# Rows of B from DRAM scratch, both decays in PSUM, and a quarter of the C products on GpSimd

**Profiler page.** One profiled execution on the slowest core, in us unless ns is written; L12 is line 12 of the kernel. 1 busy time (PEld: TensorE's weight loads), 2 busy tenths in 40 slices (PEclk: granted clock), 3 DMA queues, 4 the chain that ended last, 5 costly groups with the idle time before them and its releaser, 6 DMA issues. The chain is left out here.

```text
span 793.5 us, 6498 instructions; the slowest of 8 cores (788.3 to 793.5 us)
## 1 busy us (share of the span) xinstructions
PE 598.4 (75%) x2311; PEld 254.0 (32%) x2311; DVE 638.2 (80%) x619; ACT 416.1 (52%) x451; POOL 434.1 (55%) x163
## 2 busy tenths in 40 slices
PE   5886657666586898666855765677898989889897
PEld 2342112112122333321211221222467854323454
DVE  0689999999999757999999999996345264598745
ACT  3657444454454266665434445442125564599952
POOL 0237999869999411779997699993104210000000
PEclk9787999789979699789799899998697989999999
DMA  9341210211000003031021020000000000000000
GB/s 270 104 118 27 53 26 1 53 26 39 15 0 1 0 0 80 0 76 31 0 53 26 1 53 0 1 0 0 1 0 1 1 2 0 1 1 1 1 1 7
DMA packets 5215, 21.29 MB, mean 27 GB/s; under 512 B 928, under 2 KB 1312, under 8 KB 4928
## 3 DMA queue, kind: packets, MB, share of 16 engines
q1 hardware_dynamic: 5184, 20.89, 10.4%
HBM read 8.17 MB, written 0.13 MB: 10 GB/s over the span
## 5 line engine op out<-in xcount | busy, mean ns | idle before, releaser
L1159 PE MATMUL P_y<-prod,shared_weights 128*64 128x512 f32 x544 | 172.1, 724 | 74.1 <-DVE prod L873 74.0
L426 POOL TENSOR_TENSOR spare<-soft,spare 128x1024 f32<-128x1024 f32 x60 | 184.6, 3097 | 22.9 <-ACT spare L573 22.9
L583 ACT ACTIVATE P_m<-lqhk,A_neg 128x1024 f32<-128x1024 f32 x64 | 71.6, 1119 | 110.2 <-DVE state L863 71.9
L426 POOL TENSOR_TENSOR nrm<-soft,spare 128x1024 f32<-128x1024 f32 x32 | 117.4, 3668 | 0.0
L1159 PE MATMUL P_c<-parts,pick_bc 64*128 64x512 f32 x128 | 51.3, 483 | 73.3 <-DVE prod L873 68.7
L426 POOL TENSOR_TENSOR fourth<-soft,spare 128x1024 f32<-128x1024 f32 x32 | 77.3, 2416 | 50.0 <-ACT spare L573 47.8
L573 ACT COPY spare<-P_b 128x1024 f32<-128x1024 f32 x64 | 64.7, 1011 | 73.9 <-PE P_b L1159 68.1
L873 DVE TENSOR_TENSOR prod<-state,P_c 128x1024 f32<-128x1024 f32 x84 | 99.9, 1189 | 0.1
L583 ACT ACTIVATE fourth<-delta,A_neg 128x1024 f32<-128x1024 f32 x64 | 73.5, 1149 | 28.1 <-DVE state L863 15.1
L1159 PEld LDWEIGHTS P_y<-prod,shared_weights 128*64 128x64 f32 x544 | 31.5, 152 | 168.6 <-DVE prod L873 131.1
L1159 PEld LDWEIGHTS P_c<-parts,pick_bc 64*128 64x128 f32 x128 | 20.9, 204 | 133.0 <-DVE prod L873 127.8
(11 more groups left out here) (328 smaller groups left out, 1051.3 us busy)
## 6 DMA issues: line engine op xcount, KB each, us to landing
soft<-soft SPq DMA_DIRECT2D x24, 256.0 KB, 2.9
lqhk<-delta SPq DMA_DIRECT2D x16, 256.0 KB, 3.7
shared_weights<-in_shared_w SPq DMA_DIRECT2D x1, 3892.0 KB, 22.8
delta<-delta SPq DMA_DIRECT2D x8, 256.0 KB, 4.4
entry_weights<-in_entry_w SPq DMA_DIRECT2D x2, 961.0 KB, 5.7
delta<-in_pick_w SPq DMA_DIRECT2D x1, 1024.0 KB, 11.7
pick<-in_select_w SPq DMA_DIRECT2D x1, 384.0 KB, 13.4
shared_weights<-in_shared_w SPq DMA_DIRECT2D x1, 289.0 KB, 3.7
```

Source lines behind the costliest of these rows:

```text
L426: nc.gpsimd.tensor_tensor(drives_of[n % 4], (du_high if dh else du_low)[:, kk % 2, :], b_all[:, pair % 2, :], ALU.mult).then_inc(drive_out ...
L583: nc.scalar.activation(decays[dh], step_high[:, kk, :] if dh else step_low[:, kk % 2, :], ACT.Exp, scale=A_neg[:, t, at:at + 1]).then_inc( ...
L1159: return nc.tensor.matmul(out[:, part], lhsT, rhs[:, part], start=start, stop=stop)
```

**Old kernel.**

| what | before |
|---|---|
| time, median of 3 executions | 793.34 us |
| the profiled execution, its own time | 795.5 us |
| its span in the profile | 793.5 us |
| VectorE (DVE) busy | 638.2 us, 80% |
| GpSimd (POOL) busy | 434.1 us, 55% |
| ScalarE (ACT) busy | 416.1 us, 52% |
| TensorE (PE) busy | 598.4 us, 75% |
| between 80 and 130 us: DVE busy | 50.0 of 50 us |
| between 80 and 130 us: POOL busy | 50.0 of 50 us |
| between 80 and 130 us: ACT busy | 24.0 of 50 us |

**Task.**

```python
def _selective_scan(u, delta, A, Bm, Cm, D):       # per image: 4 directions k, 128 channels, N = 16 states, L = 1024
    def step(h, inp):
        ut, dt, bt, ct = inp
        dA = jnp.exp(dt[..., None] * A)                              # the decay
        h = dA * h + dt[..., None] * bt[:, :, None, :] * ut[..., None]   # the drive: delta * u * B
        y = jnp.sum(h * ct[:, :, None, :], axis=-1)                  # the C product, summed over states
        return (h, y)
...
def _vss_block(...):          # run twice, with weights of its own
    # layer norm, in_proj, 3x3 depthwise convolution, silu -> x_row, x_col (its transpose)
    x_dbl = jnp.einsum('bkdl,kcd->bkcl', xs, x_proj_w)
    dts, Bs, Cs = jnp.split(x_dbl, [DT_RANK, DT_RANK + D_STATE], axis=2)
    delta = jax.nn.softplus(dts + dt_proj_b[None, :, :, None])
    out_y = _selective_scan(xs, delta, A, Bs, Cs, Ds.reshape(K, D_INNER))
    # the four directions added, layer norm, gate by silu(z), out_proj, residual
```

**Patch.**

- B: ScalarE copies 32 rows of B of two directions to SBUF, one DMA writes them to scratch in DRAM, and for each pair two DMAs of 64 partitions (256 KB each) broadcast the pair's rows from there into one of three slots. The matmuls and ScalarE's copies for B are gone.
- Decays: the upper unit's decay goes to P_b in PSUM, which B left; only a block's last decay is in SBUF.
- Ring: scans write into a ring of six buffers, and the C product is formed in place. Scan n waits until unit n - 6 is folded.
- GpSimd forms the products of pairs 1, 5, 9, ... (8 of 32, 16 of 64 units a block): ScalarE copies that pair's C rows from P_c to SBUF, and GpSimd multiplies after the drives of the pair two further on. TensorE folds such a pair after the next one.
- At the block's ends: the second block's weights have buffers of their own and are loaded and prepared in the first block ahead of its scan; the matmuls of the residual stand before the last folds.

```diff
--- before.py
+++ after.py
+RING = 6
+POOL_PAIRS = tuple(range(1, PAIRS, 4))
...
+        b_rows = sb("b_rows", [128, L])
+        b_store = nc.dram_tensor("b_store", (LAYERS, 2, 2 * NS, L), F32, kind="Internal").ap()
...
+        b_slots = spare[:, 0, :], spare[:, 1, :], fourth[:, 3, :]
+        c_copy = fourth[:, 0, :]
...
-        states = state[:, 0, :], state[:, 1, :], fourth[:, 0, :]
-        decays = P_m[:], fourth[:, 3, :]
+        ring = [prod4[:, i, :] for i in range(4)] + [state[:, i, :] for i in range(2)]
+        decays, last_decay = (P_m[:], P_b[:]), fourth[:, 3, :]
...
+                def store_b(c):
+                    sp.wait_ge(b_copied.sem, b_copied.at(t, c + 1))
+                    rows = slice(64 + 32 * c, 96 + 32 * c)
+                    sp.dma_start(b_store[t, c], b_rows[rows]).then_inc(b_written.sem, 16)
+
+                def load_b(j):
+
+                    pair, (kk, m) = t * PAIRS + j, divmod(j, MS)
+                    row = NS * (kk % 2) + m
+                    if m == 0 and kk % 2 == 0:
+                        sp.wait_ge(b_written.sem, b_written.at(t, 16 * (kk // 2 + 1)))
+                    if pair >= 3:
+                        sp.wait_ge(*driven(2 * pair - 5))
+                    for q, rows in enumerate((lower, upper)):
+                        state_row = b_store[t, kk // 2, row + q * MS, :]
+                        sp.dma_start(b_slots[pair % 3][rows], state_row.unsqueeze(0).broadcast_to([DH, L])).then_inc(
+                            b_slot_in[pair % 3].sem, 16)
...
+                store_b(0)
+                spread_steps(0)
+                load_b(0)
+                spread_du(0)
+                spread_upper(0)
+                load_b(1)
+                store_b(1)
+                load_b(2)
+                for j in range(3, PAIRS):
+                    load_b(j)
+                    kk, m = divmod(j, MS)
+                    if m == MS - 1 and kk + 1 < KD:
+                        spread_steps(kk + 1)
...
-                        pool.wait_ge(b_out.sem, pair + 1)
                         if pair % PAIRS == 0:
                             continue
+                        pool.wait_ge(*b_in(pair))
...
-                                                    b_all[:, pair % 2, :], ALU.mult).then_inc(drive_out.sem, 1)
+                                                    b_slots[pair % 3], ALU.mult).then_inc(drive_out.sem, 1)
+                        if pair % PAIRS - 2 in POOL_PAIRS:
+                            times_c_pool(pair - 2)
+
+                def times_c_pool(pair):
+
+                    pool.wait_ge(c_copied.sem, by_pool(pair))
+                    pool.wait_ge(scanned.sem, 2 * pair + 2)
+                    for n in (2 * pair, 2 * pair + 1):
+                        last = nc.gpsimd.tensor_tensor(ring[n % RING], ring[n % RING], c_copy, ALU.mult)
+                    last.then_inc(pool_multiplied.sem, 1)
...
+                def take_b_rows(c, P):
+
+                    act.wait_ge(proj_mm.sem, proj_mm.at(t, c + 1))
+                    if t:
+                        act.wait_ge(b_written.sem, b_written.at(t - 1, 16 * (c + 1)))
+                    nc.scalar.copy(b_rows[64 + 32 * c:96 + 32 * c], P[64:96]).then_inc(b_copied.sem, 1)
+
+                take_b_rows(0, P_b)
+                nc.scalar.copy(parts[0:64, 0, :], P_b[0:64]).then_inc(part_row.sem, 1)
+                take_step(1)
+                take_b_rows(1, P_y)
+                take_step(2)
...
-                def take_b(pair):
-                    act.wait_ge(b_mm.sem, pair + 1)
-                    if pair >= 2:
-                        act.wait_ge(*driven(2 * pair - 3))
-                    nc.scalar.copy(b_all[:, pair % 2, :], P_b[:]).then_inc(b_out.sem, 1)
+                def copy_c(pair):
+
+                    act.wait_ge(c_mm.sem, pair + 1)
+                    if by_pool(pair) > 1:
+                        act.wait_ge(pool_multiplied.sem, by_pool(pair) - 1)
+                    nc.scalar.copy(c_copy, P_c[:]).then_inc(c_copied.sem, 1)
...
+                    to = decays[dh]
+                    if n % UNITS == 1:
+                        act.wait_ge(part_two.sem, part_two.at(t, 1))
+                    if n % UNITS == UNITS - 1:
+                        to = last_decay
+                        act.wait_ge(*driven(n - 4))
+                    nc.scalar.activation(to, step_high[:, kk, :] if dh else step_low[:, kk % 2, :], ACT.Exp,
...
-                        if 0 < kk * MS + m < PAIRS - 1:
-                            take_b(first + kk * MS + m + 1)
+                        if kk * MS + m - 1 in POOL_PAIRS:
+                            copy_c(first + kk * MS + m - 1)
                         decay_of(kk, m, 1)
...
-                    i = n % 2
                     dve.wait_ge(exp_out.sem, n + 1)
                     dve.wait_ge(*driven(n))
-                    if n >= 3:
-                        dve.wait_ge(multiplied.sem, n - 2)
+                    if n >= RING:
+                        dve.wait_ge(summed.sem, folded_units((n - RING) // 2))
+                    decay = last_decay if n % UNITS == UNITS - 1 else decays[n % 2]
                     nc.vector.tensor_tensor_scan(
-                        states[n % 3][:, back], decays[i][:, back], drives_of[n % 4][:, back], 0.0,
+                        ring[n % RING][:, back], decay[:, back], drives_of[n % 4][:, back], 0.0,
                         ALU.mult, ALU.add).then_inc(scanned.sem, 1)
 
                 def times_c(n):
 
                     dve.wait_ge(scanned.sem, n + 1)
                     dve.wait_ge(c_mm.sem, n // 2 + 1)
-                    if n >= 4:
-                        dve.wait_ge(summed.sem, n - 3)
-                    nc.vector.tensor_tensor(prod4[:, n % 4, :], states[n % 3], P_c[:],
-                                            ALU.mult).then_inc(multiplied.sem, 1)
+                    nc.vector.tensor_tensor(ring[n % RING], ring[n % RING], P_c[:], ALU.mult).then_inc(multiplied.sem, 1)
 
                 first, end = t * UNITS, (t + 1) * UNITS
                 for n in range(first, end):
                     kk, i = divmod(n - first, 2 * MS)
                     scan(slice(None, None, -1) if ORDER[kk] >= 2 else slice(None), n)
-                    if n > first:
+                    if n > first and (n - 1 - first) // 2 not in POOL_PAIRS:
                         times_c(n - 1)
...
+                def spread_c(pair):
+
+                    j = pair - t * PAIRS
+                    kk, m = divmod(j, MS)
+                    if j and j - 1 in POOL_PAIRS:
+                        pe.wait_ge(c_copied.sem, by_pool(pair - 1))
+                    elif j:
+                        pe.wait_ge(multiplied.sem, by_vector(2 * pair - 1))
+                    product(P_c, pick_bc[0:64, MS * (kk % 2) + m, :], parts[0:64, kk // 2, :]).then_inc(c_mm.sem, 1)
...
+                for pair in range(first, end - 1):
+                    j = pair - first
+                    spread_c(pair + 1)
...
+                    if j not in POOL_PAIRS:
+                        pe.wait_ge(multiplied.sem, by_vector(2 * pair + 1))
+                        add_up(pair, 0)
+                        add_up(pair, 1)
+                    if j in SKIP_PAIRS:
+                        add_skipped(SKIP_PAIRS.index(j))
+                    elif j + 1 != 2 * MS and pair + 2 < end:
+                        hold_pace()
+                    if j - 1 in POOL_PAIRS:
+                        pe.wait_ge(pool_multiplied.sem, by_pool(pair - 1))
+                        add_up(pair - 1, 0)
+                        add_up(pair - 1, 1)
```

More of the change, by code:

```diff
@@ L49, with by_vector, by_pool, fold_order @@
 BLOCKS = (1, 3, 2, 0)
+RING = 6
+POOL_PAIRS = tuple(range(1, PAIRS, 4))
+def by_vector(n):
+    t, i = divmod(n + 1, UNITS)
+    full = sum(2 for j in range(PAIRS) if j not in POOL_PAIRS)
+    return t * full + sum(1 for k in range(i) if k // 2 not in POOL_PAIRS)
+def by_pool(pair):
+    t, j = divmod(pair, PAIRS)
+    return t * len(POOL_PAIRS) + sum(1 for k in POOL_PAIRS if k <= j)
+def fold_order():
+    order = []
+    for j in range(PAIRS):
+        if j not in POOL_PAIRS:
+            order.append(j)
+        if j - 1 in POOL_PAIRS:
+            order.append(j - 1)
+    return order
+FOLD_ORDER = fold_order()
+def folded_units(pair):
+    t, j = divmod(pair, PAIRS)
+    return t * UNITS + 2 * FOLD_ORDER.index(j) + 2
 def columns(spec):
@@ L110, in flag @@
             return Flag(ctx.enter_context(nc.semaphore(name)), per)
-        EW = sb("entry_weights", [128, ENTRY_COLS])
+        EW = [sb(f"entry_weights_{i}", [128, ENTRY_COLS]) for i in range(LAYERS)]
         LW = [sb(f"layer_weights_{i}", [128, LAYER_COLS]) for i in range(LAYERS)]
@@ L248, in program @@
         x_in, early_in, pick_arrived = (flag(n, 16) for n in ("x_in", "early_in", "pick_arrived"))
-        layer_in, late_in = flag("layer_in", 32), flag("late_in", 32)
```

(81 more changed lines are left out.)

162 lines of the change are left out of this document (53 added, 109 removed).

**Effect.** Run time went up by 4.6%.

The changed kernel takes 830.28 us (median of 4, 829.5 to 831.33) against 794.49 us for the kernel before on the same chips: a ratio of 1.0456, with a 95% interval of 1.0428 to 1.0485. It is slower by 4.6%.

What follows compares the result with a forecast made beforehand. VectorE was taken to set the pace in the scan stage. From 793.3 us, 35.5 for products and 8 for held scans came off, 8 for waits was added, block ends counted zero: 758 us, range 744 to 775.

Steps and rivals of the forecast that it cites:

- VectorE sets the pace with 2.20 us a scan and 1.11 a product: Scan stage: VectorE works without a gap, 3.31 us a unit for 128 units.
- 32 products taken away save 35.5 us: Scan stages: 32 C products leave VectorE's path at 1.11 us each, 35.5 us less.
- both terms of 8 us: Scan stages: minus 8 us for scans' excess in two both-operands-in-SBUF forms, plus 8 us allowed for waits over both blocks.
- the kinds that the forecast named: Scan stages: scans waiting for a drive behind two GpSimd products, or for a decay behind softplus calls; 8 us allowed.
- Drives and scans no longer hold each other up once the decays are in PSUM: Scan stage: drives take 2.35 us instead of 4.35, scans 2277 ns instead of 2433 and 2699.
- the claim that half of GpSimd's busy time was waiting: Scan stage, kernel before: GpSimd looks full but half is waiting; a drive takes 2.35 us alone, 4.35 meeting an SBUF-decay scan.
- GpSimd with 188 us a block keeps up with VectorE's 194: Per block: GpSimd's 80 operations at 2.35 us fit beside VectorE's 64 scans and 48 products, with little slack.
- An allowance of 8 us for all waits: Both blocks: an estimated 8 us added for scans waiting for a drive or a decay, now that VectorE is faster.
- The ends of the blocks put at zero: Blocks' ends: B's DRAM trip delays first drives, but copies, matmuls and two subtractions go; net zero.
- The way to the other side: Scan stages: GpSimd lags, VectorE waits out 4.7 us in each of 16 pairs, 75 us, giving 825 us; slower 0.03.

**Why the prediction was wrong.**

The forecast was 758 us (744 to 775), faster by 4.5%; the kernel took 830 us, slower by 4.6%.

The main cause: TensorE issues in a fixed order, and the fold of a GpSimd pair (the eight matmuls that add the pair's two products into PSUM) stands behind three things: the wait for VectorE's product of the pair after it, the spread of the next C rows, and that pair's own fold. In the first such place GpSimd's products were ready at 75.64 us and their fold began at 81.2. In the ring of six buffers a scan must wait for just that fold, and so VectorE, the engine that sets the pace, lost 62.9 us in 14 waits of 3.7 to 5.6 us. With that fold alone moved to the front of the iteration the kernel took 774.5 us, and no scan waited for a fold; with GpSimd's products cut to 8 of 1024 columns and the order kept it took 832.8 us, with 64.0 us of the same waits. So it is TensorE's order, and not how fast the products are made.

Point by point:

- VectorE sets the pace with 2.20 us a scan and 1.11 a product, and 32 products taken away save 35.5 us: right. With the fold in its new place the two scan stages took 405.2 us, against 440.4 before. That this is almost the 404.9 that the forecast comes to (440.4 - 35.5 - 8 + 8) is luck, as both terms of 8 us were about half of what was measured. The scans and drives that held each other up had cost 15 us and not 8: with every product back on VectorE the stages took 425.3 us. And with the fold moved 15 us of waits were left and not 8 (405.2 against 425.3 - 35.5); only 4.3 of them were scans waiting for a drive or a decay, the kinds that the forecast named, and 11.3 were products waiting for their C rows.
- Drives and scans no longer hold each other up once the decays are in PSUM: right. Every drive took 2.39 us or less, where they took up to 4.37, and the scans 2.29 or less, where they took up to 4.52. In the Trainium skill, SBUF — State Buffer, section "🔬 SBUF: two separate sides", the port pair that VectorE and GpSimd share is an exclusive lock, taken by a VectorE operation in a two-port mode or with two SBUF inputs (the latter only against a GpSimd operation that reads SBUF), and held for the whole instruction. The traces agree: a scan with its decay in PSUM has one SBUF input, and beside it GpSimd was never held. But the claim that half of GpSimd's busy time was waiting was too high: the 124 drives took 379 us before, 88 us more than at 2.35 each, so about a quarter.
- GpSimd with 188 us a block keeps up with VectorE's 194: right, and it was the wrong engine to watch. It was done with a pair's products at 75.64 us where the fold ended at 84.97.
- An allowance of 8 us for all waits: this is the step that failed, with 62.9 us for one kind of wait alone. The forecast went from GpSimd's finish straight to the next scan. Between the two stand, in TensorE's order, the wait for VectorE's next product, a C spread, the other pair's fold, a zero matmul and the fold itself. From the C spread on this took from 76.61 to 84.97, 8.4 us, while VectorE had 3.3 us of work left (a scan, 2.20, and a product, 1.11) before it needed the buffer. The difference, 5 us, is the wait.
- TensorE had no term in the sum. With B's matmuls gone and the folds held, its idle time came in longer pieces (between 60 and 250 us 18 waits of 3.9 us on average, where there had been 44 of 1.5), and its granted clock in the scans fell from 0.88 and 0.91 to 0.75. At that clock the folds on the chain took up to 3.7 us instead of 1.9. With extra zero matmuls in its idle time and nothing else changed the clock was 0.88 and 0.89, the waits 31.6 us, and the kernel took 800.7 us. With every product on VectorE, where no scan waits for a fold, the clock was still only 0.78 and 0.79, so most of its fall does not come from the held folds. Which other part of the change lowers it was not tried by itself.
- The ends of the blocks put at zero: wrong by 16 us (18 with the rest of the kernel). Each first scan came 4 us later in its stage: B's first row goes to DRAM and back, and the spread of delta times u stands behind it in the DMA queue. With the spread put first, the first drive waited for the row itself, 11.9 us from the issue of its store, and the first scan came no earlier. The last sum of each block came 3.0 and 4.7 us later, as one more fold, that of a GpSimd pair (2.8 us), stood between, and the C spread and fold ahead of it ran at the lower clock (2.1 us more). The four residual matmuls ahead of the last fold (4.2 us) are not the reason: with them in the same place and every product on VectorE the sum came 8.9 us after the last scan, against 13.7 with the change and 10.7 and 9.0 before it. With these matmuls put behind the last fold, on top of the new fold order, the kernel took 766.4 us instead of 774.5.
- The way to the other side (GpSimd lags, and VectorE waits out both of its products in each of 16 pairs) was named with 825 us and given 3 chances in 100. The 830 that came is near to it by luck: GpSimd did not lag, and the waits came from TensorE's order.

**What to carry to other kernels.**

When work moves to another engine, follow its result to the one who waits for the buffer, through every instruction that the engine which consumes it must issue first: here TensorE's fixed order, and not GpSimd's time, cost 63 us on VectorE, the pacing engine. Compare that chain with the slack that the ring's depth gives (six buffers are three pairs, so a pair must be folded before the third one after it is scanned), and place the consuming instruction where its data come ready, not where the program text has a gap. When a sum agrees with the measured stage, check its terms one by one: here two errors of 7 us hid each other. And when an engine loses work, read its granted clock again: the instructions that stay on the chain can become slower.

**What the runs showed of the hardware.**

- TensorE's granted clock fell from 0.88 to 0.75 (60 to 250 us) when B's matmuls left (302 in the window instead of 377) and its idle time went from 44 waits of 1.5 us on average to 18 of 3.9; with zero matmuls put into its idle time (412 in the window) it was 0.88 again, and more matmuls made the kernel 30 us faster.
- A broadcast load of one 4 KB row to 64 partitions (256 KB) landed 4.0 us after its issue (median of 128), where copies of 256 KB within SBUF landed after 2.9 us in the kernel before and 4.4 us beside these loads. 128 of them raised the DMA share from 0.11 to 0.39 between 60 and 250 us, and no compute engine waited for a DMA there.
- The scan, with 1024 steps of 128 partitions, took 2.26 to 2.29 us in the changed kernel, whether its decay was in PSUM or (two scans) in SBUF; in the kernel before single scans took up to 4.52 us, all of them with decay and drive in SBUF and beside a drive on GpSimd.
